# A top-2 expert layer that sends each token through DRAM to its two experts, in blocks of 128 rows

## The chip, the cores and the metric

The kernel runs on one core of a Trainium2 chip. The metric is the device time of one execution in microseconds (us); lower is better. The profile is one execution, recorded by the hardware profiler.

## What is computed

Twelve sublayers are applied to 2048 tokens (2 x 1024) of 128 numbers each, in float32. Each adds its result to `x`, behind a layer norm. The sublayer that is changed, called `moe2` in the kernel, stands in the chain twice, before and after the recurrent layer:

```python
def _swiglu(t, a, b, c):
    return jax.nn.silu(t @ a) * (t @ c) @ b
logits = xt @ gate_w.T
scores = jax.nn.softmax(logits, axis=-1)
topk_w, topk_i = jax.lax.top_k(scores, K)
comb = jnp.zeros((T, E), x.dtype).at[jnp.arange(T)[:, None], topk_i].add(topk_w)
for e in range(E):
    y = y + comb[:, e:e + 1] * _swiglu(xt, w1[e], w2[e], w3[e])
return y + _swiglu(x, sw1, sw2, sw3)
...
x = x + 0.5 * _L2_ffn_ref(_layernorm(x, axis=-1), ...)
```

There are E = 8 experts of which each token uses K = 2. An expert is 128 -> 352 -> 128 wide, the shared one (`sw1`, `sw2`, `sw3`) 128 -> 192 -> 128.

## The kernel before

The whole state stays in SBUF as `xT`, [128 features, 2048 tokens], and in a normed copy `xn`. `build` calls the sublayers one after another; each is one block of five hand-written programs, one for each engine, that are held together by semaphores, and the next sublayer's block begins when this one's has ended. SP issues the loads. A float32 matmul stands in the trace as two PE instructions, here called passes; a transpose as one.

`load_input` loads `xT` and the constants. On the same SP queue it then fills four DRAM buffers for the sublayer `moe1`: `m1_sent` (L203) and `m1_got` (L204), two of each. The first sublayer, `peer`, issues its loads behind them on that queue, among them `pr_gamma`, which its first VectorE instruction (L2131) needs.

`moe2` (L1561) is dense. It norms all tokens into `xn`, takes the logits of the gate with 16 small matmuls (`gate_pe`), and finds the two largest of eight on VectorE in a chain of small steps over [128 tokens, 16 tiles, 8 experts] (L1698 to L1737); in each the semaphore `gate_order` makes the next step wait. The result is a coefficient for every token and expert, zero for all but two. A loop then goes over four chunks of 512 tokens, and in it over the eight experts and the shared one: `up` (L1621, L1622) makes two products for each of three pieces of the hidden width, ScalarE takes the Silu (L1660), VectorE multiplies (L1747), `down` (L1631) goes back to 128 features, four short matmuls (L1637) spread the coefficients over the partitions, VectorE weighs (L1756) and POOL adds into `xT` (L1681).

`moe1` (L1304) is a different expert layer, with one expert of eight for a token and room for 321 tokens in each. It does not use the norm of the other layers: PE turns the tokens into rows with the gate's matrix appended (L1370), the norm and gate follow on row form, and VectorE works out each token's place. POOL then sends 16 tiles of 128 rows to their places in `m1_sent` with one indirect DMA for each tile (L1465), each row with its weight and its token number behind it. SP waits for all of them and loads each expert's rows (L1359). For each expert PE turns the rows (L1390), goes up (L1398) and down (L1408, L1409), VectorE multiplies by the weights (L1489, L1493), and POOL scatters the results to `m1_got` by token number (L1471, three DMAs an expert). When all have landed SP loads them back (L1363), PE turns them (L1425) and VectorE adds them to `xT` (L1556). `build` clears and frees the semaphores of `peer`, `attn0` and `moe1` after their last call (`retire`).

Of the kernel before, what the change touches and what calls it, by code (L numbers as in the profile page):

```python
# [30 lines left out]
(IDENT, MEAN, ONES64, ONES8, TRI, ONES, ROT, DENSEL, MASKN, MASKT, REV, SELH) = range(12)  # L31
NCONST = 12
# [18 lines left out]
AUG = P + E1  # L51

# [9 lines left out]
class Kernel:  # L62


    def __init__(self, nc, dram, top):
# [16 lines left out]
        self.m1_got = [nc.dram_tensor(f"m1_got_{r}", (N, P), F32, kind="Internal").ap() for r in range(2)]  # L82
        self.wg1 = self.sb(top, "wg1", [P, E1])
# [107 lines left out]
def load_input(k):  # L191
    nc = k.nc
    loaded, folded, prepared = k.sem("loaded"), k.sem("folded"), k.sem("prepared")
    with nc.Block() as block:
        @block.sync
        def _(sp):
# [4 lines left out]
            sp.dma_start(k.gate1[:, 0:P], k.dram["centre"]).then_inc(loaded, 16)  # L201
            for r in range(2):
                sp.dma_start(k.m1_sent[r], k.dram["m1_empty"]).then_inc(k.sem("emptied"), 16)  # L203
                sp.dma_start(k.m1_got[r], k.dram["m1_zero"]).then_inc(k.sem("emptied"), 16)  # L204

        @block.vector
        def _(dve):
            dve.wait_ge(loaded, 80)
# [5 lines left out]
            dve.wait_ge(prepared, 4)  # L214

        @block.tensor
        def _(pe):
            pe.wait_ge(loaded, 80)
            nc.tensor.matmul(k.bank[:, 0, 0:E1], k.gate1[:, 0:P], k.wg1[:], start=True, stop=True).then_inc(folded, 1)
# [1084 lines left out]
def moe1(k, L, rep):  # L1304
# [8 lines left out]
    with ExitStack() as ctx:  # L1313
# [32 lines left out]
        with nc.Block() as block:  # L1346
# [111 lines left out]
            def _(pool):  # L1458
                pool.wait_ge(k.sem("emptied"), 64)
# [101 lines left out]
def moe2(k, L, rep):  # L1561
    nc, d = k.nc, k.dram
    s = lambda name: k.sem("m2_" + name)
    FC = len(F2_CHUNKS)
    SH = [P, NT, E2]
    NE2 = E2 + 1
    n0 = rep * NC * NE2
    UPS = E2 * FC + len(SF2_CHUNKS)
    f0 = rep * NC * UPS
    with ExitStack() as ctx:  # L1570
        w1 = k.sb(ctx, "m2_w1", [P, E2 * F2 + SF2])
        w3 = k.sb(ctx, "m2_w3", [P, E2 * F2 + SF2])
        w2 = k.sb(ctx, "m2_w2", [P, UPS, P])
        wg = k.sb(ctx, "m2_wg", [P, E2])
        lg = k.sb(ctx, "m2_lg", SH)
        ex = k.sb(ctx, "m2_ex", SH)
        hot = k.sb(ctx, "m2_hot", SH)
        rest = k.sb(ctx, "m2_rest", SH)
        coef = k.sb(ctx, "m2_coef", SH)
        best = k.sb(ctx, "m2_best", [P, NT, 1])  # L1580
        pick = k.sb(ctx, "m2_pick", [P, NT, 1])
        prob = k.sb(ctx, "m2_prob", [P, NT, 1])
        coefT = k.sb(ctx, "m2_coefT", [4 * E2, NC, P])
        g = k.sb(ctx, "m2_g", [P, 2, CH])
        h = k.sb(ctx, "m2_h", [P, 2, FC, CH])
        cb = k.sb(ctx, "m2_cb", [P, 2, CH])
        wy = k.sb(ctx, "m2_wy", [P, 2, CH])

        def chunks(ex_):

            base = ex_ * F2
            return [(base + lo, w, ex_ * FC + i) for i, (lo, w) in enumerate(F2_CHUNKS if ex_ < E2 else SF2_CHUNKS)]

        with nc.Block() as block:
            @block.sync
            def _(sp):
                sp.dma_start(wg[:], d["m2_wg"]).then_inc(s("gate_loaded"), 16)
                sp.dma_start(w1[:], d["m2_w1"]).then_inc(s("loaded"), 16)
                sp.dma_start(w3[:], d["m2_w3"]).then_inc(s("loaded"), 16)
                sp.dma_start(w2[:].rearrange("p e m -> p (e m)"), d["m2_w2"]).then_inc(s("loaded"), 16)  # L1600

            @block.tensor
            def _(pe):
                norm_pe(k, pe, L)
                pe.wait_ge(k.sem("ln_ready"), norm_ready(L))
                pe.wait_ge(s("gate_loaded"), 16 * (rep + 1))
                gate_pe(k, "m2_", wg, True)
                pe.wait_ge(s("coef"), rep + 1)
                for c in range(NC):
                    mm = nc.tensor.transpose(k.bank[0:4 * E2, 3, c * P:(c + 1) * P],  # L1610
                                             coef[:, 4 * c:4 * c + 4, :].rearrange("p t e -> p (t e)"), k.c(IDENT))
                mm.then_inc(s("coef_turned"), 1)
                pe.wait_ge(s("coefT"), rep + 1)
                pe.wait_ge(s("loaded"), 48 * (rep + 1))


                def up(c, ex_):
                    for lo, w, u in chunks(ex_):
                        m = f0 + c * UPS + u
# [22 lines left out]
                with pe.Fori(0, NC) as c:  # L1642
                    up(c, 0)
                    for ex_ in range(1, NE2):
                        up(c, ex_)
                        down(c, ex_ - 1)
# [721 lines left out]
```

## Time and profile before

| | |
|---|---|
| runs of the kernel before, us | 4224.77, 4230.3, 4232.13 (median 4230.3) |
| profiled execution, us | 4233.0, of which the span from first to last instruction is 4230.9 |
| mean granted TensorE clock | 0.849 of full speed |
| busy: PE, VectorE, ScalarE, POOL | 3329.7, 2327.4, 1597.4, 795.6 us |
| DMA moved | 72.16 MB |

Times in the profile count from the span's start. PE is TensorE's matmuls, PEld its weight loads, DVE is VectorE, ACT ScalarE, SPq the DMA issues of SP. L1234 is a line of the kernel before. A row of a timeline gives start, duration, engine, line, operation, the tensors written and read, their shape, how many instructions are merged in it, and in brackets the idle time of the engine before it with what ended it. The clock is TensorE's, as a share of 2.4 GHz; it has two levels, 1.2 and 2.4 GHz, and a value between them is a mean.

### The profile page before, as it was taken

The numbers are of one execution on the slowest core, as the hardware profiler recorded it, in microseconds if no ns is written. First come the engines' busy times: TensorE is split into PE (matmuls) and PEld (weight loads), VectorE is DVE, ScalarE is ACT, GpSimd is POOL, SyncE is SP. The second block draws the span as 40 slices with busy tenths as digits, with TensorE's granted clock in tenths as the row PEclk, the third lists the DMA queues.
The fourth block names the chain that finished last, engine by engine and source line by source line (L and its number), as shares of the span: only waits on it lengthen the run. The fifth ranks groups of instructions, "written<-read, shape, count | busy, mean of one in ns | idle before, by whom it ended". The sixth has DMA issues, their size and how long they took to land. (4 is left out here: it accounts for less than half of the span.)

```text
span 4230.9 us, 44462 instructions
## 1 busy us (share of the span) xinstructions
PE 3329.7 (79%) x15826; PEld 1753.7 (41%) x15826; DVE 2327.4 (55%) x5795; ACT 1597.4 (38%) x2280; POOL 795.6 (19%) x602
## 2 busy tenths in 40 slices
PE   6777889999987777655657768997599985776777
PEld 4777633333336777422323344443244432222223
DVE  6888656667668887164434313334533334665664
ACT  4544445555546444222323322222122232333334
POOL 2566200000005654430000031110011133000000
PEclk8899999999998899776777878998799985666768
DMA  2000000000000000211110021000000002011000
GB/s 86 1 1 1 20 0 1 0 1 1 1 10 1 1 1 21 70 49 20 16 24 12 13 72 58 0 0 4 25 21 0 0 21 40 12 19 17 12 13 15
DMA packets 44537, 72.16 MB, mean 17 GB/s; under 512 B 13253, under 2 KB 30571, under 8 KB 42404
## 3 DMA queue, kind: packets, MB, share of 16 engines
q1 hardware_dynamic: 41780, 66.04, 6.6%
q0 software_dynamic: 2560, 3.58, 0.3%
q8 instruction: 114, 1.87, 0.2%
q14 instruction: 83, 0.68, 0.1%
HBM read 58.29 MB, written 17.78 MB: 18 GB/s over the span
## 5 line engine op out<-in xcount | busy, mean ns | idle before, releaser
L1993 PE MATMUL banks<-sq,pr_e 128*128 128x128 f32 x4096 | 523.7, 296 | 170.6 <-DVE pr_e L2195 170.6
L1993 PEld LDWEIGHTS banks<-sq,pr_e 128*128 128x128 f32 x4096 | 518.7, 212 | 176.7 <-issue 176.7
L2121 POOL TENSOR_TENSOR pr_pair<-pr_sims 128x1024 f32<-128x1024 f32 x256 | 481.1, 1912 | 350.7 <-DVE pr_e L2195 350.0
L877 PE MATMUL banks<-as_stack 72*128 72x512 bf16 (+3 forms) x768 | 293.3, 423 | 300.8 <-DMA as_stack<-pieces_k 198.7
L1183 DVE TENSOR_REDUCE as_mx<-banks 128x1 f32<-128x512 f32 (+3 forms) x512 | 290.3, 586 | 325.3 <-PE banks L880 251.0
L2087 ACT ACTIVATE banks<-pr_pair,pr_shift 128x1024 f32<-128x1024 f32 x256 | 283.3, 1114 | 329.6 <-DVE pr_e L2195 274.8
L564 ACT ACTIVATE a_e<-banks,a_shift,a_length 128x1024 f32<-128x1024 f32 x256 | 294.3, 1200 | 253.1 <-PE banks L436 253.1
L2195 DVE SCALAR_TENSOR_TENSOR pr_e<-pr_pair,pr_best,banks 128x1024 f32<-128x1024 f32 x256 | 317.8, 1272 | 46.6 <-ACT banks L2087 44.6
L1078 ACT ACTIVATE as_e<-as_clipped 128x1024 f32<-128x1024 f32 (+7 forms) x256 | 171.4, 680 | 323.9 <-DVE as_clipped L1248 323.9
L877 PEld LDWEIGHTS banks<-as_stack 72*128 72x128 bf16 x768 | 83.9, 112 | 495.6 <-DVE as_mx L1183 192.9
L912 PE MATMUL banks<-as_stack 99*128 99x512 bf16 (+3 forms) x768 | 256.1, 399 | 39.4 <-DMA as_stack<-maxima 16.2
L1078 ACT ACTIVATE as_e<-banks 128x1024 f32<-128x1024 f32 (+7 forms) x256 | 160.5, 649 | 325.7 <-PE banks L914 324.8
L1747 DVE TENSOR_TENSOR m_h<-m_g,banks 128x512 f32<-128x512 f32 (+1 forms) x208 | 142.5, 686 | 239.8 <-ACT m_g L1660 239.8
L436 PE MATMUL banks<-a_unit,a_keys 64*128 64x512 f32 x1024 | 257.1, 621 | 15.1 <-ACT a_e L564 13.9
L1248 DVE SCALAR_TENSOR_TENSOR as_clipped<-banks,as_floor 128x1024 f32<-128x1024 f32 (+7 forms) x256 | 189.5, 753 | 132.2 <-PE banks L914 111.1
L449 PE MATMUL banks<-a_e,a_v 128*64 128x512 f32 x1024 | 248.3, 605 | 0.0
L1681 POOL TENSOR_TENSOR xT<-xT,m_wy 128x512 f32<-128x512 f32 x72 | 91.2, 1266 | 769.4 <-DVE m_wy L1756 768.3
L647 DVE TENSOR_TENSOR a_esum<-a_esum,a_e 128x1024 f32<-128x1024 f32 x192 | 222.5, 1215 | 11.7 <-ACT a_e L564 11.7
L1621 PE MATMUL banks<-xn,m_w 128*128 (+1 forms) x416 | 222.2, 616 | 6.1 <-DVE m_h L1747 3.9
L1660 ACT ACTIVATE m_g<-banks 128x512 f32<-128x512 f32 (+1 forms) x208 | 123.5, 595 | 247.5 <-PE banks L1622 247.5
L1622 PE MATMUL banks<-xn,m_w 128*128 (+1 forms) x416 | 214.5, 597 | 0.0
L927 PE MATMUL banks<-as_e,as_v 128*32 128x512 f32 (+3 forms) x1536 | 208.6, 666 | 0.3 <-ACT as_e L1078 0.3
(325 smaller groups left out, 4887.5 us busy)
## 6 DMA issues: line engine op xcount, KB each, us to landing
as_stack<-pieces_q SPq DMA_DIRECT2D x144, 64.0 KB
as_stack<-pieces_k SPq DMA_DIRECT2D x144, 64.0 KB
m_w<-m_w SPq DMA_DIRECT2D x4, 2048.0 KB
m_w<-m_w SPq DMA_DIRECT2D x4, 1504.0 KB, 7.8
m_w<-m_w SPq DMA_DIRECT2D x2, 1664.0 KB, 13.7
m_sent<-m_empty SPq DMA_DIRECT2D x2, 1560.0 KB, 12.6
m_taken<-m_sent SPq DMA_DIRECT2D x16, 195.0 KB, 4.3
m_back<-m_got SPq DMA_DIRECT2D x8, 256.0 KB, 3.8
```

The source lines that it names most:

```text
L436: mm = nc.tensor.matmul(k.bank[:, 2 * h + c, :], keys[rows, it % 2, j * P:(j + 1) * P], unit[rows, it % 2, c * CH:(c + 1) * CH], start=Tru ...
L449: mm = nc.tensor.matmul(k.bank[cols, 4 + c, :], v[:, b * JT + j, p * P + 64 * h:p * P + 64 * h + 64], e[:, n % RING, h, c * CH:(c + 1) * C ...
L564: nc.scalar.activation(e[:, n % RING, h, :], SCORE[h], ACT.Exp, bias=shift[:, head + h:head + h + 1], scale=length[:, it // PAIRS * JT + j ...
L647: vec.tensor_tensor(esum[:, it % 2, h, :], before, e[:, n % RING, h, :], ALU.add).then_inc(s("esum"), 1)
L877: mm = nc.tensor.matmul(k.bank[:, 4 + n % 2, 0:hi - lo], stack[0:TERMS * DH, u, q_of, g, t * P:end], stack[0:TERMS * DH, u, k_of, g, lo:hi ...
L912: nc.tensor.matmul(out[:, lo:(c + 1) * CH], stack[0:MAXROW + PIECES, u, k_of, g, j * P:(j + 1) * P], stack[0:MAXROW + PIECES, u, q_of, g, ...
L1078: nc.scalar.activation(e[:, j % 2 * HG + g, j * P:], x[:, j * P:], ACT.Exp).then_inc(s("exp"), 1)
L1183: vec.tensor_reduce(to, k.bank[:, 4 + n % 2, 0:hi - lo], AX.X, ALU.max).then_inc(s("max"), 1)
L1993: mm = nc.tensor.matmul(k.bank[:, 4 + ec // 4, (ec % 4) * P:(ec % 4 + 1) * P], e[:, u, h, ec * P:(ec + 1) * P], diag[:, u, h, :], start=h ...
L2087: nc.scalar.activation(k.two_banks(2 * (h % 2)), pair[:, h % RING].rearrange("p a b -> p (a b)"), ACT.Exp, bias=shift[:, u, h:h + 1]).then ...
L2121: g.tensor_tensor(pair[:, h % RING], a, b, ALU.add).then_inc(s("pairs"), 1)
L2195: v.scalar_tensor_tensor(out=e[:, u, h, :], in0=pair[:, h % RING].rearrange("p a b -> p (a b)"), scalar=best[:, u, h, TOPK - 1:TOPK], in1= ...
```

## The change

`moe2` is rewritten after the pattern of `moe1`. Tokens are turned into rows with the gate's matrix appended (a second folded matrix, `gate2`), and `moe2` joins the layers that do without the common norm. VectorE finds first and second choice as two separate tables, `each`. Each of the 4096 pairs of token and choice is given a place: an expert's rows begin at a multiple of 128 after those of the experts before it, so that 39 blocks of 128 rows (`BLOCKS`: 32 and up to 7 for partly filled ones) hold all pairs, and each block belongs to one expert, whose number is worked out in `owned`. POOL copies the rows once (`doubled`) and sends 32 tiles. Meanwhile the shared expert is computed for all tokens and added to `xT`. SP loads the blocks in six groups. For each block PE reads the block's expert from `owned` with `value_load` and uses it to pick the slices of `w1`, `w3` and `w2`; the tokens are turned (`turn`), both products taken with the tokens as the stationary operand (`up`), the hidden rows turned (`turn_hidden`) and multiplied (`down`). POOL scatters each block to `m2_got`, which has a row for each pair. At the end SP loads both halves back in eight loads and PE adds the two rows of each token while it turns them. The loops are written out; the four-chunk loop is gone. `load_input` also fills the two `m2_sent` buffers, and the semaphores of `moe2` are retired after its second call. Two constant matrices that nothing reads are dropped, which renumbers the others.

In the diff the gate's steps that are as in `moe1`, the shared expert's three programs and the host's tables are left out.

```diff
+BLOCKS = 2 * N // P + 7
...
+        self.m2_sent = [nc.dram_tensor(f"m2_sent_{r}", (BLOCKS * P, ROW), F32, kind="Internal").ap() for r in range(2)]
+        self.m2_got = [nc.dram_tensor(f"m2_got_{r}", (2 * N, P), F32, kind="Internal").ap() for r in range(2)]
+        self.gate2 = self.sb(top, "gate2", [P, AUG])
+        self.wg2 = self.sb(top, "wg2", [P, E2])
...
+            sp.dma_start(k.wg2[:], k.dram["m2_wg"]).then_inc(loaded, 16)
+            sp.dma_start(k.gate2[:, 0:P], k.dram["centre"]).then_inc(loaded, 16)
             for r in range(2):
                 sp.dma_start(k.m1_sent[r], k.dram["m1_empty"]).then_inc(k.sem("emptied"), 16)
                 sp.dma_start(k.m1_got[r], k.dram["m1_zero"]).then_inc(k.sem("emptied"), 16)
+            for r in range(2):
+                sp.dma_start(k.m2_sent[r], k.dram["m2_empty"]).then_inc(k.sem("emptied"), 16)
...
             def _(sp):
-                sp.dma_start(wg[:], d["m2_wg"]).then_inc(s("gate_loaded"), 16)
+                sp.dma_start(plan[:], d["m2_plan"]).then_inc(s("planned"), 16)
+                with nc.allow_non_contiguous_dma(reason="one id a row"):
+                    sp.dma_start(rows[:, :, :, P + 1:P + 2].rearrange("p z t a -> p (z t) a"), d["m2_ids"].unsqueeze(2))\
+                        .then_inc(s("ids"), 16)
                 sp.dma_start(w1[:], d["m2_w1"]).then_inc(s("loaded"), 16)
                 sp.dma_start(w3[:], d["m2_w3"]).then_inc(s("loaded"), 16)
-                sp.dma_start(w2[:].rearrange("p e m -> p (e m)"), d["m2_w2"]).then_inc(s("loaded"), 16)
+                sp.dma_start(w2[:], d["m2_w2"]).then_inc(s("loaded"), 16)
+                sp.wait_ge(s("sent"), 16 * 2 * NT * (rep + 1))
+                for n, (lo, hi) in enumerate(zip(GROUPED, GROUPED[1:])):
+                    src = sent[lo * P:hi * P, :].rearrange("(j p) c -> p j c", p=P)
+                    sp.dma_start(taken[:, lo:hi, :], src).then_inc(s("taken%d" % n), 16)
+                sp.wait_ge(s("scattered"), 16 * BLOCKS * (rep + 1))
+                for q in range(4):
+                    for z in range(2):
+                        src = got[z * N + q * CH:z * N + (q + 1) * CH, :].rearrange("(t p) c -> p t c", p=P)
+                        sp.dma_start(back[:, z, 4 * q:4 * q + 4, :], src).then_inc(s("back%d" % q), 16)
...
-                norm_pe(k, pe, L)
...
+                pe.wait_ge(s("s_added"), (rep + 1) * NC)
+                pe.wait_ge(s("placed"), rep + 1)
+                pe.wait_ge(s("owned"), rep + 1)
...
+                def turn(b):
+                    if b in GROUPED:
+                        pe.wait_ge(s("taken%d" % GROUPED.index(b)), 16 * (rep + 1))
+                    if b >= 2:
+                        pe.wait_ge(s("xe"), n0 + b - 1)
+                    nc.tensor.transpose(k.bank[:, 4 + b % 2, 0:P], taken[:, b, 0:P], k.c(IDENT)).then_inc(s("turned_in"), 1)
+                def up(b, expert):
+                    pe.wait_ge(s("xe"), n0 + b + 1)
+                    if b >= 2:
+                        pe.wait_ge(s("hidden"), n0 + b - 1)
+                    for i, w in enumerate((w1, w3)):
+                        mm = nc.tensor.matmul(k.bank[:, 2 * (b % 2) + i, 0:F2], xe[:, b % 2, :], w[:, ds(expert * F2, F2)],
+                                              start=True, stop=True)
+                    mm.then_inc(s("up"), 1)
+                def turn_hidden(b):
+                    pe.wait_ge(s("hidden"), n0 + b + 1)
+                    if b >= 1:
+                        pe.wait_ge(s("hT"), n0 + b)
+                    for lo, w in F2_CHUNKS:
+                        mm = nc.tensor.transpose(k.bank[0:w, 6, lo:lo + P], h[:, b % 2, lo:lo + w], k.c(IDENT))
+                    mm.then_inc(s("turned_h"), 1)
+                def down(b, expert):
+                    pe.wait_ge(s("hT"), n0 + b + 1)
+                    if b >= 1:
+                        pe.wait_ge(s("y"), n0 + b)
+                    for i, (lo, w) in enumerate(F2_CHUNKS):
+                        mm = nc.tensor.matmul(k.bank[:, 7, 0:P], hT[0:w, b % 2, lo:lo + P],
+                                              w2[0:w, ds(expert * (FC * P) + i * P, P)], start=i == 0, stop=i == FC - 1)
                     mm.then_inc(s("down"), 1)
...
+                experts = {}
+                turn(0)
+                for b in range(BLOCKS + 2):
+                    if b < BLOCKS:
+                        experts[b] = pe.value_load(owned[0:1, b:b + 1], min_val=0, max_val=E2 - 1)
+                    if b + 1 < BLOCKS:
+                        turn(b + 1)
+                    if b < BLOCKS:
+                        up(b, experts[b])
+                    if 1 <= b <= BLOCKS:
+                        turn_hidden(b - 1)
+                    if b >= 2:
+                        down(b - 2, experts.pop(b - 2))
+                for q in range(4):
+                    pe.wait_ge(s("back%d" % q), 32 * (rep + 1))
+                    for i in range(4):
+                        for z in range(2):
+                            mm = nc.tensor.matmul(k.bank[:, q, i * P:(i + 1) * P], back[:, z, 4 * q + i, :], k.c(IDENT),
+                                                  start=z == 0, stop=z == 1)
+                    mm.then_inc(s("turned_back"), 1)
...
+                n0 = rep * BLOCKS
+                for b in range(BLOCKS + 1):
+                    if b < BLOCKS:
+                        act.wait_ge(s("up"), n0 + b + 1)
+                        if b >= 2:
+                            act.wait_ge(s("hidden"), n0 + b - 1)
+                        nc.scalar.activation(g[:, b % 2, :], k.bank[:, 2 * (b % 2), 0:F2], ACT.Silu).then_inc(s("gated"), 1)
+                    if b >= 1:
+                        act.wait_ge(s("turned_h"), n0 + b)
+                        if b >= 3:
+                            act.wait_ge(s("down"), n0 + b - 2)
+                        lo, w = F2_CHUNKS[-1]
+                        nc.scalar.copy(hT[:, (b - 1) % 2, 0:lo], k.bank[:, 6, 0:lo])
+                        nc.scalar.copy(hT[0:w, (b - 1) % 2, lo:lo + P], k.bank[0:w, 6, lo:lo + P]).then_inc(s("hT"), 1)
...
-                for c in range(NC):
-                    for ex_ in range(NE2):
-                        n = n0 + c * NE2 + ex_
-                        pool.wait_ge(s("weighed"), n + 1)
-                        pool.wait_ge(s("added"), n)
-                        nc.gpsimd.tensor_tensor(k.xT[:, ds(c * CH, CH)], k.xT[:, ds(c * CH, CH)], wy[:, ex_ % 2, :],
-                                                ALU.add).then_inc(s("added"), 1)
-                pool.wait_ge(s("added"), n0 + NC * NE2)
+                for b, w in TB:
+                    pool.wait_ge(s("kept"), rep * NT + PER * b + w)
+                    nc.gpsimd.tensor_copy(rows[:, 1, PER * b:PER * b + w, 0:P], rows[:, 0, PER * b:PER * b + w, 0:P])\
+                        .then_inc(s("doubled"), 1)
+                pool.wait_ge(k.sem("emptied"), 96)
+                pool.wait_ge(s("index"), rep + 1)
+                pool.wait_ge(s("weight"), rep + 1)
+                pool.wait_ge(s("ids"), 16 * (rep + 1))
+                for z in range(2):
+                    if z == 1:
+                        pool.wait_ge(s("doubled"), (rep + 1) * len(TB))
+                    for t in range(NT):
+                        n = z * NT + t
+                        nc.gpsimd.indirect_dma_start(sent, bass.IndirectOffsetOnAxis(ap=index[:, n:n + 1], axis=0),
+                                                     rows[:, z, t, :], None, bounds_check=BLOCKS * P - 1,
+                                                     oob_is_err=False).then_inc(s("sent"), 16)
+                for b in range(BLOCKS):
+                    pool.wait_ge(s("y"), rep * BLOCKS + b + 1)
+                    nc.gpsimd.indirect_dma_start(got, bass.IndirectOffsetOnAxis(ap=taken[:, b, P + 1:P + 2].bitcast(U32), axis=0),
+                                                 y[:, b, :], None, bounds_check=2 * N - 1,
+                                                 oob_is_err=False).then_inc(s("scattered"), 16)
...
+                dve.wait_ge(s("ranks"), rep + 1)
+                rank, total = k.bank[:, 7, 0:P], k.bank[:, 7, P:P + E2]
+                v.tensor_tensor(over[:], total.unsqueeze(2).broadcast_to([P, E2, NT]),
+                                steps_.unsqueeze(1).broadcast_to([P, E2, NT]), ALU.is_gt).then_inc(order, 1)
+                in_order()
+                v.tensor_reduce(blocks[:].rearrange("p a e -> p e a"), over[:], AX.X, ALU.add).then_inc(order, 1)
+                in_order()
+                for i, part in enumerate((strict, upto)):
+                    q = v.tensor_tensor(before[:, i], blocks[:].broadcast_to([P, E2, E2]),
+                                        part.rearrange("p (a e) -> p a e", a=E2), ALU.mult)
+                q.then_inc(order, 1)
+                in_order()
+                v.tensor_reduce(base[:], before[:], AX.X, ALU.add).then_inc(order, 1)
+                in_order()
+                v.scalar_tensor_tensor(out=slot[:], in0=rank.rearrange("p (t e) -> p t e", e=E2), scalar=-1.0,
+                                       in1=base[:, 0].rearrange("p e a -> p a e").broadcast_to(SH), op0=ALU.add,
+                                       op1=ALU.add).then_inc(s("placed"), 1)
+                dve.wait_ge(s("placed"), rep + 1)
+                v.tensor_tensor(at[:], each[:], slot[:].unsqueeze(1).broadcast_to(wide), ALU.mult).then_inc(order, 1)
+                in_order()
+                v.tensor_reduce(place[:], at[:], AX.X, ALU.add).then_inc(order, 1)
+                in_order()
+                v.tensor_copy(index[:], place[:].rearrange("p z t a -> p (z t a)")).then_inc(s("index"), 1)
+                v.tensor_tensor(passed[:], base[0:1, 1].rearrange("p e a -> p a e").broadcast_to([1, BLOCKS, E2]),
+                                numbers[0:1, :].rearrange("p (b e) -> p b e", e=E2), ALU.is_le).then_inc(order, 1)
+                in_order()
+                v.tensor_reduce(owner[:], passed[:], AX.X, ALU.add).then_inc(order, 1)
+                in_order()
+                v.tensor_scalar(owned[:], owner[:].rearrange("p b a -> p (b a)"), float(E2 - 1), None, ALU.min)\
+                    .then_inc(s("owned"), 1)
...
+                def copy_tokens(b):
+                    dve.wait_ge(s("turned_in"), n0 + b + 1)
+                    if b >= 2:
+                        dve.wait_ge(s("up"), n0 + b - 1)
+                    v.tensor_copy(xe[:, b % 2, :], k.bank[:, 4 + b % 2, 0:P]).then_inc(s("xe"), 1)
+                copy_tokens(0)
+                for b in range(BLOCKS + 2):
+                    if b + 1 < BLOCKS:
+                        copy_tokens(b + 1)
+                    if b < BLOCKS:
+                        dve.wait_ge(s("gated"), n0 + b + 1)
+                        if b >= 2:
+                            dve.wait_ge(s("turned_h"), n0 + b - 1)
+                        v.tensor_tensor(h[:, b % 2, :], g[:, b % 2, :], k.bank[:, 2 * (b % 2) + 1, 0:F2], ALU.mult)\
+                            .then_inc(s("hidden"), 1)
+                    if b >= 2:
+                        dve.wait_ge(s("down"), n0 + b - 1)
+                        v.tensor_scalar(y[:, b - 2, :], k.bank[:, 7, 0:P], taken[:, b - 2, P:P + 1], None, ALU.mult)\
+                            .then_inc(s("y"), 1)
+                for q in range(4):
+                    dve.wait_ge(s("turned_back"), rep * 4 + q + 1)
+                    x = k.xT[:, q * CH:(q + 1) * CH]
+                    v.tensor_tensor(x, x, k.bank[:, q, :], ALU.add).then_inc(s("added"), 1)
+                dve.wait_ge(s("added"), rep * 4 + 4)
...
-OWN_NORM = ("moe1",)
-PREFIX = {"peer": "pr_", "attn0": "a0_", "moe1": "m1_"}
+OWN_NORM = ("moe1", "moe2")
+PREFIX = {"peer": "pr_", "attn0": "a0_", "moe1": "m1_", "moe2": "m2_"}
```

## Rows read from the trace of the kernel before

**Rows 1.** Stretches: length, busy PE, PEld, DVE, ACT, POOL, clock, DMA, GB/s.

```profile
2585.30:2896.90 311.60, 311.55 (x880) 142.60 (x880) 95.57 (x139) 84.48 (x139) 43.04 (x34) 0.99 0.00 0
1722.30:1780.60 58.30, 57.44 (x328) 44.47 (x328) 8.91 (x24) 18.00 (x33) 20.21 (x21) 0.95 0.12 34
1794.20:2445.50 651.30, 417.13 (x2336) 186.34 (x2336) 291.33 (x524) 190.97 (x316) 44.34 (x23) 0.74 0.14 23
```

**Rows 2.** Timeline where the two changed layers begin and the next layers begin.

```profile
2556.80 0.35 SPq L1597 DMA_DIRECT2D m_wg<-m_wg  x1
...
2900.09 0.33 SPq L1795 DMA_DIRECT2D dr_w<-dr_w  x1
...
3059.26 0.33 SPq L1597 DMA_DIRECT2D m_wg<-m_wg  x1
...
3407.06 0.33 SPq L250 DMA_DIRECT2D bit_w<-bit_w  x1
```

**Rows 3.** Timeline of the first `moe1`, from its start to the first expert.

```profile
1684.06 3.94 PE L1370 MATMUL banks<-gate,xT 128*128 128x136 f32 x32 [2.01 <-PEq L101]
...
1698.04 1.16 POOL L1465 DMA_INDIRECT m_sent<-m_rows,m_index  x1 [26.97 <-DVE m_index L1541]
...
1717.38 0.97 POOL L1465 DMA_INDIRECT m_sent<-m_rows,m_index  x1 [0.30 <-issue]
...
1722.30 1.30 PE L1390 MATMUL banks<-const,m_taken 128*128 128x128 f32 x6 [27.00 <-DMA m_taken<-m_sent]
...
1723.65 4.42 PE L1398 MATMUL banks<-m_xe,m_w 128*128 128x321 f32 x8
```

**Rows 4.** First `moe2`, VectorE, second choice: first and last of seven steps.

```profile
2579.68 0.29 DVE L1713 SCALAR_TENSOR_TENSOR m_rest<-m_hot,m_lg 128x128 f32<-128x128 f32 x1
...
2581.62 0.29 DVE L1726 TENSOR_TENSOR m_hot<-m_hot,m_rest 128x128 f32<-128x128 f32 x1
```

**Rows 5.** Timeline of the first `moe1`, PE: the third expert and what follows.

```profile
1735.02 2.38 PE L1398 MATMUL banks<-m_xe,m_w 128*128 128x321 f32 x8
...
1738.63 1.16 PE L1408 MATMUL banks<-m_w,m_h 128*128 128x128 f32 x8
...
1739.72 0.48 PE L1409 MATMUL banks<-m_b,const 1*128 1x128 f32 x2
...
1741.84 2.38 PE L1398 MATMUL banks<-m_xe,m_w 128*128 128x321 f32 x8
```

**Rows 6.** Groups of the first `moe1`: instruction, count, busy us, mean ns, idle before.

```profile
L1454 ACT ACTIVATE m_h<-banks,m_b 128x321 f32<-128x321 f32 x32 | 16.7, 529 | 28.6 <-PE banks L1398 28.4
...
L1489 DVE TENSOR_TENSOR m_y<-banks,m_taken 128x256 f32<-128x256 f32 x8 | 3.4, 425 | 44.2 <-PE banks L1409 44.2
```

**Rows 7.** Timeline of the end of the second `moe1`: last product, loads back, sums.

```profile
2541.39 0.34 DVE L1493 TENSOR_SCALAR m_y<-banks,m_taken 65x128 f32<-65x128 f32 x1
...
2547.24 2.01 SPq L1363 DMA_DIRECT2D m_back<-m_got  x4
...
2550.09 1.97 PE L1425 MATMUL banks<-const,m_back 128*128 128x128 f32 x8 [9.08 <-DMA m_back<-m_got]
...
2552.48 1.69 PE L1425 MATMUL banks<-const,m_back 128*128 128x128 f32 x8 [0.42 <-DMA m_back<-m_got]
...
2553.63 1.29 DVE L1556 TENSOR_TENSOR xT<-xT,banks 128x512 f32<-128x512 f32 x2 [0.85 <-PE banks L1425]
```

**Rows 8.** Start of the program: timeline of two instructions, and the first stretch.

```profile
3.39 0.61 SPq L203 DMA_DIRECT2D m_sent<-m_empty  x1
...
26.07 0.15 DVE L2131 TENSOR_SCALAR pr_gamma<-pr_gamma 128x1 f32<-128x1 f32 x1 [16.97 <-DMA pr_gamma<-pr_gamma]
...
0.00:26.30 26.30, 6.55 (x10) 2.83 (x10) 0.86 (x6) 1.28 (x1) 0.20 (x4) 0.84 0.93 327
```

**Rows 9.** DMA issues: size and median us from issue to landing.

```profile
m_wg<-m_wg SPq DMA_DIRECT2D x2, 4.0 KB, 1.9
...
as_nw<-a_nw SPq DMA_DIRECT2D x1, 1.0 KB, 4.8
```

More of the change, by code:

```diff
@@ new lines, in moe2 @@
+        each = k.sb(ctx, "m2_each", [P, 2, NT, E2])
+        at = k.sb(ctx, "m2_at", [P, 2, NT, E2])
+        weigh = k.sb(ctx, "m2_weigh", [P, 2, NT, E2])
+        place = k.sb(ctx, "m2_place", [P, 2, NT, 1])
+        weight = k.sb(ctx, "m2_weight", [P, 2, NT, 1])
+        index = k.sb(ctx, "m2_index", [P, 2 * NT], U32)
+        count = k.sb(ctx, "m2_count", [P, P])
+        over = k.sb(ctx, "m2_over", [P, E2, NT])
+        blocks = k.sb(ctx, "m2_blocks", [P, 1, E2])
+        before = k.sb(ctx, "m2_before", [P, 2, E2, E2])
@@ L1586, in moe2 @@
[L1586 to L1592, printed above, removed]
+        prob = k.sb(ctx, "m2_prob", [P, 1, NT, 1])
+        rstd = k.sb(ctx, "m2_rstd", [P, NT, 1])
+        early = k.sb(ctx, "m2_early", [P, 1])
+        rows = k.sb(ctx, "m2_rows", [P, 2, NT, ROW])
+        taken = k.sb(ctx, "m2_taken", [P, BLOCKS, ROW])
@@ L1594, in moe2, with tokens @@
+        aug = k.gate2
+        later_, same, steps_, strict, upto, numbers = [plan[:, lo:hi] for lo, hi in PLAN_PARTS]
+        def tokens(b, w, lo, hi):
+            return k.bank[:, b, 0:w * AUG].rearrange("p (t n) -> p t n", n=AUG)[:, :, lo:hi]
         with nc.Block() as block:
@@ L1609, in _ @@
+                nc.tensor.matmul(k.bank[:, 7, P:P + E2], count[:], same, start=True, stop=True).then_inc(s("ranks"), 1)
                 for c in range(NC):
[L1610 to L1613, printed above, removed]
+                    pe.wait_ge(s("kept"), rep * NT + NT)
+                    for i in range(TILES):
+                        mm = nc.tensor.transpose(k.bank[:, c, i * P:(i + 1) * P], rows[:, 0, c * TILES + i, 0:P], k.c(IDENT))
+                    mm.then_inc(s("turned_x"), 1)
@@ L1662, in weights @@
-                def weights(c, ex_):
-                    n = n0 + c * NE2 + ex_
-                    act.wait_ge(s("spread"), rep * NC * E2 + c * E2 + ex_ + 1)
-                    act.wait_ge(s("weighed"), n - 1 if ex_ > 1 else n - ex_)
-                    nc.scalar.copy(cb[:, ex_ % 2, :], k.bank[:, 4 + ex_ % 2, :]).then_inc(s("cb"), 1)
-                with act.Fori(0, NC) as c:
-                    gate(c, 0)
-                    for ex_ in range(1, NE2):
-                        gate(c, ex_)
-                        weights(c, ex_ - 1)
+                for b, w in TB:
+                    act.wait_ge(s("turned"), rep * len(TB) + b + 1)
+                    nc.scalar.activation(sq[:, PER * b:PER * b + w, :], tokens(b, w, 0, P), ACT.Square).then_inc(s("square"), 1)
@@ L1762, in _ @@
[L1762 to L1767 removed]
+                v.tensor_tensor(rows[:, :, :, P:P + 1], weight[:], prob[:].broadcast_to([P, 2, NT, 1]), ALU.mult)\
+                    .then_inc(s("weight"), 1)
+                dve.wait_ge(s("planned"), 16 * (rep + 1))
+                dve.wait_ge(s("ranks"), rep + 1)
```

250 lines of the change are left out of this document (144 added, 106 removed).

## The prediction

> **What bounds the kernel now.** I read the stretches first, then the boundaries of the changed layer, then the older expert layer that already works through DRAM. In the stretches the reader is to see that one layer of the changed kind keeps PE busy for 311.55 of 311.6 us at a granted clock of 0.99 [rows 1]: nothing but PE's own work sets its length. The boundaries give the two calls of `moe2`: 2556.80 to 2900.09 is 343.3 us, 3059.26 to 3407.06 is 347.8 us, together 691.1 us [rows 2], a sixth of the span. In that stretch every token goes through all eight experts. PE at its faster level (2.4 GHz; the clock row says 0.99) can only be made shorter by giving it less to do, and two experts of eight is a quarter of the work. What the change pays for that is seen in `moe1`, which routes tokens by the same calls: gate, indirect sends, loads, work, indirect scatters, loads back.
>
> **The new `moe2`, stage by stage**, from the layer's first instruction; `moe1` is the yardstick.
>
> *Gate to first send.* `moe1` begins at 1684.06 and POOL's first send starts at 1698.04: 14.0 us [rows 3]. The new layer has the second choice on top: seven VectorE steps (L1713 to L1726) that go from 2579.68 to 2581.62+0.29, 2.2 us [rows 4]. By the diff the placing then has nine small steps for six, two of them twice as wide (256 columns; 0.425 us for that size, [rows 6]), at the same 0.32 us a step: 1.2 us more; weights and sums add about 0.6, part of it under PE's two rank matmuls. 14.0+2.2+1.2+0.6 = 18.0. The six POOL copies into the second half of `rows` run while VectorE is still placing, and cost nothing while VectorE is later; without that cover they would cost at most six steps of POOL, some 4 us.
>
> *Sends.* POOL's sends follow each other at (1717.38-1698.04)/15 = 1.29 us, and the first transpose on PE comes 1722.30-1698.04 = 24.3 us after the first send with 16 sends [rows 3]. With 32 sends: 24.3+16x1.29 = 44.9. The first block is turned at 18.0+44.9 = 62.9 us. The shared expert is now done in this time: four chunks of eight up and four down passes, 48 passes of 512 columns. The old expert loop has 880 passes in 311.55 us [rows 1], 256 of them the short ones that spread weights (0.136 each, below), which leaves (311.55-34.8)/624 = 0.44 for one of 512 columns: about 21 us and its hand-offs; it starts at about 18 us and even at half the clock fits before 62.9. Uncovered it would cost those 21 us.
>
> *Blocks.* 39 of them (4096 rows of 128 plus 7), whatever the gate picks. One expert of `moe1` takes PE 1741.84-1735.02 = 6.82 us for 8 up passes of 321 columns, 30 down passes and 3 transposes [rows 5]. A down pass is (1739.72-1738.63)/8 = 0.136 us; a pass that is bound by its weight load is 3.94/32 = 0.123 [rows 3]; so an up pass is (6.82-30x0.136-3x0.123)/8 = 0.296. A new block has 4 up passes of 352 columns (0.296x352/321 = 0.325), 6 down passes and 4 transposes: 1.30+0.82+0.49 = 2.61 us. ScalarE (a Silu of 352 columns and two copies: 0.53 for 321 columns [rows 6], some 1.3 us) and VectorE (three steps under 0.5 us) stay under that, POOL's scatter (1.29) too; the loop works on block b+1, b, b-1 and b-2 at once, so that their chain of some 1.5 us from `up` to `turn_hidden` lies under PE's other groups.
>
> *The number read on PE.* No row shows PE reading a number out of SBUF and using it as an address. It stands ahead of each block's work in PE's program, so everything PE does next is queued behind it. From below it costs nothing, if PE's sequencer has already issued passes that the array is still working on. From above I take the landing of a 4 KB load, 1.9 us [rows 9], as the slowest small fetch of its kind. Nearest are instructions that read a few numbers and form addresses: an issue on SP's queue, 0.61 us [rows 8], and one indirect send on POOL, 0.97 us [rows 3]. I take 0.8, their middle, wholly exposed: 3.41 us a block, 39x3.41 = 133.0 us. The Trainium skill (DMA: Bandwidth & Descriptors, section Latency and other measured facts) gives a floor of about 600 ns for a `tensor_load`; with that as the whole cost the time below would be an estimate of 3982 us, and no row here tests it yet.
>
> *Cold start and drain.* PE waits before the first block; `moe1` does as well, and its first 8 up passes take 4.42 us against 2.38 later [rows 3, 5]: +2.0. The last block has its Silu, product, turn, copies and down passes alone: about 3 us.
>
> *The way back.* In the second `moe1` the last product ends at 2541.73, with three scatters still to issue, and the load back is issued at 2547.24; with one scatter to issue that is 5.5-2x1.29 = 2.9. Two of the four loads are in by 2550.09, 2.85 us on, the third by 2552.48 at the latest, so that a 256 KB load takes some 1.2 us [rows 7]. There are now eight, two for each quarter: the first pair by 4.05 us, the last by 4.05+3x2.4 = 11.25. Sums through PE take 16 passes a quarter instead of four transposes; `moe1` has its four at 1.97 us for eight, 0.22 each, at the slower clock [rows 7], which gives 3.5 a quarter and 4.05+4x3.5 = 18.1; at the full clock the loads set it, 13.2. With the last add 0.7 and the next layer 0.5: 2.9+1.2+13.2 = 17.3 to 22.2. I take 20.
>
> *Sum.* 62.9+2.0+133.0+3+20 = 220.9 us for each call, 441.8 for both, against 691.1: 249.3 less.
>
> **What it costs elsewhere.** `load_input` fills two more DRAM buffers, 39x128 rows of 520 bytes each, 5.19 MB together, on SP's queue ahead of the first layer's weights. VectorE's first work in that layer waits for `pr_gamma`, 512 bytes that were issued behind the old fills, until 26.07 us, 16.97 us of idling [rows 8]; in that stretch the DMA engines are 0.93 busy at 327 GB/s [rows 8]. 5.19 MB at that pace are 15.9 us that nothing hides: everything in the first layer waits for this. The two small loads for the folded gate lie under it. Clearing `moe2`'s semaphores at the end: 2554.92 to 2556.80 is 1.9 us between layers after the second `moe1`, which does the same [rows 2, 7], against 0.5 without: 1.4. Net: 249.3-15.9-1.4 = 232.0.
>
> The profiled execution took 4233.0 us for a span of 4230.9, and the median of the runs is 4230.3, so the same subtraction serves all: 4230.3-232.0 = **3998 us**.
>
> **Rivals.** *PE's clock falls.* The block loop has a short pause in each block. In the attention layer, where PE is busy 417 of 651 us, the granted clock is 0.74 [rows 1], a mean between 1.2 and 2.4 GHz; against it, the dense experts of `moe1` hold 0.95. At 0.74 a block's 2.61 becomes 3.53, 78x0.92 = 72 us: 4070. At 1.2 GHz throughout it is 78x2.61 = 204: 4202. The Trainium skill (TensorE: Matmul & The Clock Gate, section A second HAM failure mode) says that a PE which idles briefly between its groups of matmuls can swing between the two levels; the attention layer's 0.74 agrees.
>
> *The read is hidden.* PE still has issued passes to work on when its sequencer reads. Then a block is 2.61: 78x0.8 = 62 less, 3936. For it: PE goes from group to group without a gap in `moe1` [rows 5]; against: a block's passes are short.
>
> *The read is slow (the other side).* The net gain is used up at 232.0/78 = 2.97 us more a block, a read of 3.8 us. A load of 1 KB elsewhere landed only after 4.8 us [rows 9]; at that price 78x4.0 = 312 more: 4310, slower than before. Against it: no work on PE shows such a pause, and no other transfer is large then.
>
> *The sends are slower.* The second half of the sends takes its rows from a copy that POOL has just written. If each of these 16 took twice as long, the two calls lose 2x16x1.29 = 41: 4039. Against it: the same instruction with the same row size runs at an even 1.29 [rows 3].
>
> **How the numbers follow.** Forecast (read exposed by 0.3 to 1.9, full clock) 0.52, hidden read 0.20, falling clock 0.18, slower sends 0.05, slow read 0.05. Bounds: hidden read with the short way back and a fill that is partly covered gives 3936-5-3 = 3928; a read of 1.9 with the long way back 3998+78x1.1+4 = 4088, and the milder clock case lies inside. The range is 3926 to 4108, which leaves out the hard clock case and the slow read. About 0.2% (8 us) is what a measurement here can tell from no change. Every case but the slow read is faster: 0.94 faster, 0.01 the same, 0.05 slower.
>
> **What would show it.** In the profile after: each `moe2` some 221 us long; first send about 18 us in, 32 sends over 41 us; first block at 63; blocks 3.4 us apart with a gap on PE that is put down to its own sequencer or issue, no wait for ScalarE or VectorE; clock above 0.9 in the blocks; the first layer's VectorE starting at about 42 instead of 26 us. It is wrong if blocks come over 4.5 us apart, if the shared expert ends after the first block's load, or if the start does not move.

## The result, and the profile after

The changed kernel takes 3916.2 us (median; 3908.0 to 3918.1) against 4227.5 for the kernel before on the same chip: ratio 0.926, 95% interval 0.924 to 0.928. That is 311 us less, where 232 were forecast, and 10 us below the range. The profiled execution took 3916.9 us, span 3915.1.

The boundaries of the changed layer, on SP's queue (start, duration, line; compare [rows 2]), and the start of the program on VectorE (compare [rows 8]):

```profile
42.62 0.15 DVE L2321 TENSOR_SCALAR pr_gamma<-pr_gamma 128x1 f32<-128x1 f32 x1 [33.04 <-DMA pr_gamma<-pr_gamma]
...
2572.66 0.35 SPq L1637 DMA_DIRECT2D m_plan<-m_plan  x1
...
2746.63 0.34 SPq L1985 DMA_DIRECT2D dr_w<-dr_w  x1
...
2907.66 0.33 SPq L1637 DMA_DIRECT2D m_plan<-m_plan  x1
...
3084.50 0.34 SPq L264 DMA_DIRECT2D bit_w<-bit_w  x1
```

The two calls are 174.0 and 176.8 us long, 340.3 less together than in [rows 2]. The first layer starts 16.55 us later, and at the first `moe2` 15.9 of that are left.

Inside the first call, the timeline: first and last send, the load of the blocks, the first turn, the last product, the load back, the sums on PE, the last add. The bracket is the engine's idle time before, and what ended it.

```profile
2591.30 1.01 POOL L1813 DMA_INDIRECT m_sent<-m_rows,m_index  x1 [4.77 <-DVE m_index L1912]
...
2630.88 0.97 POOL L1813 DMA_INDIRECT m_sent<-m_rows,m_index  x1 [0.30 <-issue]
...
2633.20 5.90 SPq L1647 DMA_DIRECT2D m_taken<-m_sent  x6
2635.05 0.44 PE L1705 MATMUL banks<-const,m_taken 128*128 128x128 f32 x1 [19.91 <-DMA m_taken<-m_sent]
...
2729.63 0.35 DVE L1953 TENSOR_SCALAR m_y<-banks,m_taken 128x128 f32<-128x128 f32 x1 [1.22 <-PE banks L1729]
...
2732.88 5.88 SPq L1652 DMA_DIRECT2D m_back<-m_got  x8
2736.60 8.82 PE L1750 MATMUL banks<-const,m_back 128*128 128x128 f32 x64 [7.01 <-DMA m_back<-m_got]
...
2745.45 0.69 DVE L1958 TENSOR_TENSOR xT<-xT,banks 128x512 f32<-128x512 f32 x1 [1.10 <-PE banks L1750]
```

One block on PE (turn, up, turn of the hidden rows, down) and the first turn of the next:

```profile
2659.87 0.28 PE L1705 MATMUL banks<-const,m_taken 128*128 128x128 f32 x1
2659.99 1.35 PE L1712 MATMUL banks<-m_w,m_xe 128*128 x4
2661.17 0.49 PE L1721 MATMUL banks<-const,m_h 128*128 128x128 f32 x3
2661.50 0.83 PE L1729 MATMUL banks<-m_w,m_hT 128*128 x6
2662.17 0.28 PE L1705 MATMUL banks<-const,m_taken 128*128 128x128 f32 x1
```

The turns are 2.30 us apart here, 2.294 in the mean from the seventh to the last; no bracket stands behind any row, so PE never waits. The stretches of the first call (length, then busy PE, PEld, DVE, ACT, POOL, clock, DMA, GB/s; compare [rows 1]) say the same: from 2645 on PE is busy for 82.19 of 82.30 us at a granted clock of 1.00. The 10 us before that run at 0.73 while the blocks are still being loaded.

```profile
2635.05:2645.00 9.95, 8.76 (x33) 5.90 (x34) 3.08 (x9) 2.23 (x7) 0.00 (x0) 0.73 0.97 251
2645.00:2727.30 82.30, 82.19 (x503) 65.18 (x502) 37.47 (x106) 32.04 (x109) 34.93 (x36) 1.00 0.09 26
```

The read itself can be seen, on the sequencer that feeds PE's weight loads. This is one read, in a window of 1.9 us (count, shortest/median/longest in ns, first and last start):

```profile
L1737 PEldq TENSOR_LOAD <-m_owned x1: 303/303/303, 2665.6 to 2665.6; - x1
L1737 PEldq FUSED_REGOPS  x1: 151/151/151, 2666.0 to 2666.0; - x1
L1737 PEldq SEQ_ASSERT  x1: 18/18/18, 2666.2 to 2666.2; - x1
```

In the program it stands between the down passes of one block and the turn of another. That turn runs on PE at 2666.76; the read has started at 2665.6, 1.2 us earlier, while PE still has the passes of the block before to work on.

What sets the moment of the read is a wait of the sequencer. Ahead of a block's down passes (`down`) it waits for `y` of the block before, which VectorE makes from that block's down passes; the read stands behind the passes that follow this wait. VectorE's step and the wait:

```profile
2664.66 0.35 DVE L1953 TENSOR_SCALAR m_y<-banks,m_taken 128x128 f32<-128x128 f32 x1
...
L1727 PEldq EVENT_SEMAPHORE  x1: 51/51/51, 2665.1 to 2665.1; - x1
```

VectorE is done at 2665.01 and the sequencer goes on some 0.04 us later, in this block as in the 37 others of the call that have such a wait. So the sequencer is held up in every block, and yet the passes that it has issued by the time of the read last until the next turn.

Term by term (call 1 / call 2, us): first send 18.6 (forecast 18.0); first turn 62.4 / 61.0 (62.9); 39 blocks 39x2.294 = 89.5 (133.0); what is left between the first turn and the end of the last product, 5.5 / 5.9 (cold start and drain, 5.0); way back 16.7 / 18.8 (20); clearing the semaphores after the second call 1.6 (1.4), which is 2.13 from the last add to the next layer less the 0.49 after the first call. Only the blocks are far off.

### The profile page after: what moved, and what is told of

The parts are those of the page before. It is cut to its first block and busy times, and to the rows that moved or that the text cites. A ratio compares the mean times of both kernels' runs of the same rounds, so it can differ in the third digit from the quotient of the medians.

```text
span 3915.1 us, 43442 instructions
## 1 busy us (share of the span) xinstructions
PE 2939.1 (75%) x15328; PEld 1642.7 (42%) x15328; DVE 2237.4 (57%) x5802; ACT 1519.8 (39%) x2292; POOL 848.0 (22%) x684
## 5 line engine op out<-in xcount | busy, mean ns | idle before, releaser
L450 PE MATMUL banks<-a_unit,a_keys 64*128 64x512 f32 x1024 | 254.4, 615 | 15.4 <-ACT a_e L578 14.2
L2298 POOL COPY pr_xs<-xn 128x128 f32<-128x128 f32 x32 | 9.1, 289 | 847.0 <-DVE xn L184 840.4
L450 PEld LDWEIGHTS banks<-a_unit,a_keys 64*128 64x128 f32 x1024 | 88.4, 186 | 173.7 <-ACT a_e L578 87.3
L926 PEld LDWEIGHTS banks<-as_stack 99*128 99x128 bf16 x768 | 74.6, 112 | 203.0 <-issue 103.9
L665 DVE RECIPROCAL std<-banks 128x512 f32<-128x512 f32 x32 | 107.2, 3352 | 86.9 <-PE banks L475 86.9
L1138 POOL TENSOR_TENSOR as_later<-as_later,as_v 128x128 f32<-128x128 f32 x56 | 25.5, 455 | 549.4 <-PE banks L950 545.5
```

Source lines behind the costliest of these rows:

```text
L450: mm = nc.tensor.matmul(k.bank[:, 2 * h + c, :], keys[rows, it % 2, j * P:(j + 1) * P], unit[rows, it % 2, c * CH:(c + 1) * CH], start=Tru ...
L926: nc.tensor.matmul(out[:, lo:(c + 1) * CH], stack[0:MAXROW + PIECES, u, k_of, g, j * P:(j + 1) * P], stack[0:MAXROW + PIECES, u, q_of, g, ...
```

## Experiments

**Is the read hidden, or cheap?** Two theories fit the trace: the read costs what it seems to, but under passes that PE has not finished; or it is next to nothing wherever it stands. A third is the forecast's: it is exposed, and the passes are shorter still.

`static_expert`:
```
-experts[b] = pe.value_load(owned[0:1, b:b + 1], min_val=0, max_val=E2 - 1)
+experts[b] = b * E2 // BLOCKS
```


> Leaves out the 78 reads on PE: block b takes the weights of expert 8b/39, rounded down, whatever the gate picked (so the output is another one); everything else is as in the changed kernel. Theory (the read lies under passes that were issued before it): blocks stay 2.295 us apart and the time stays at 3916 +-8 us. Rival, my forecast's way (the read is exposed, and the passes are still shorter than they look): blocks come 0.3 us or more closer together, 78 of them at least 23 us, so 3893 or less. Rival that the read is next to nothing wherever it stands: 3916 too, and the two drain runs tell it from the theory.

Measured 3912.3 us, ratio 0.926 (0.924 to 0.928), blocks 2.294 us apart. The register steps that make addresses of the number go with the read. Without all of this nothing gets shorter: none of it is exposed.

`reads_x2` and `reads_x4` (range(4)):
```
+for _ in range(2):
     experts[b] = pe.value_load(...)
```


> Each block's number is read twice in a row. In the trace of the changed kernel one read on PE's sequencer is 0.302 us for the load, 0.151 for the register step and 0.018 for the range check, and with the gaps between them some 0.65 from the first start to the last end. Theory (hidden while the sequencer still runs ahead of the array): a second read takes another 0.65 of that lead, so the time rises by anything from 0 (lead left over) to 78x0.65 = 51 us (none left): 3916 to 3967; the blocks' distance says how much lead there was. Rival (the read is next to nothing): 3916 +-8 and blocks at 2.295.

Measured 3932.0 us, ratio 0.931 (0.929 to 0.933); blocks 2.48 apart. On the sequencer one read starts 0.65 us after the other, and a block grows by 0.19: the second read fits only in part, and some 0.46 us were to spare.

> Each block's number is read four times in a row: about 2.6 us of reading on PE's sequencer in each block, more than the 2.295 us that the array needs. Theory (hidden only as long as the sequencer is ahead): the blocks are now set by the sequencer, at least 2.6+0.2 (its other register steps) = 2.8 us apart, 78x0.5 = 39 us more, and up to 3x0.65 = 1.95 a block, 152 us more: 3955 to 4068, with gaps on PE in every block. Rival (the read is next to nothing): 3916 +-8.

Measured 4016.8 us, ratio 0.952 (0.948 to 0.955); blocks 3.665 apart. PE from one block to the next:

```profile
2700.87 0.33 PE L1705 MATMUL banks<-const,m_taken 128*128 128x128 f32 x1 [0.98 <-issue]
...
2702.72 0.83 PE L1729 MATMUL banks<-m_w,m_hT 128*128 x6
2704.47 0.33 PE L1705 MATMUL banks<-const,m_taken 128*128 128x128 f32 x1 [0.92 <-issue]
```

and the stretch around them (columns as above):

```profile
2650.00:2765.00 115.00, 84.93 (x442) 60.77 (x443) 35.77 (x94) 27.60 (x94) 30.70 (x32) 1.00 0.05 17
```

"issue" is PE waiting for its own sequencer, as the forecast expected it of a single read. The wait for `y` no longer holds the sequencer up; again VectorE's step and the wait:

```profile
2699.93 0.35 DVE L1954 TENSOR_SCALAR m_y<-banks,m_taken 128x128 f32<-128x128 f32 x1
...
L1727 PEldq EVENT_SEMAPHORE  x1: 51/51/51, 2701.4 to 2701.4; - x1
```

The sequencer gets there 1.1 us after VectorE is done, so here its own steps set the pace: four reads of 0.65 us and some 1.07 us of other steps. With one read that makes 1.7 us a block, an estimate, against the array's 2.294. With two it would be 2.37, still close to the array's time, but 2.48 were measured, and in 31 of 38 blocks of the first call of `reads_x2` the wait for `y` still holds the sequencer up. So it is not the sequencer's own time alone that counts, but also when it may begin to read.

`drain_read`, and `drain_static`, the same wait without the read:
```
+if b >= 3:
+    pe.wait_ge(s("down"), n0 + b - 2)
 experts[b] = pe.value_load(...)          # drain_static: b * E2 // BLOCKS
```


> From the fourth block on, PE waits for its own last down pass before it reads the number, so that no issued pass is left to cover the read. It pays for that wait and for the read. Theory: the read is then wholly exposed, 0.6 to 0.85 us on each of 72 blocks, 43 to 61 us above drain_static; against the changed kernel 48 to 86 us more (the wait itself costs 0.1 to 0.35 a block): 3964 to 4002. Rival (the read is next to nothing): the same time as drain_static within 8 us.

> The same wait as drain_read, but no read: the expert is 8b/39 rounded down (another output). It is the yardstick for drain_read. Both theories expect the wait alone: the semaphore's way back and the first passes' issue, 0.1 to 0.35 us on 72 blocks, 7 to 25 us above the changed kernel: 3923 to 3941.

Measured 3992.6 us, ratio 0.945 (0.942 to 0.947), and 3935.5 us, ratio 0.931 (0.929 to 0.934). The blocks are 3.388 and 2.579 us apart: 0.81 us for a read with nothing to hide under, together with the register steps that use its number, and 72x0.81 = 58 us, where the two times differ by 57. PE in `drain_read`:

```profile
2681.22 0.83 PE L1729 MATMUL banks<-m_w,m_hT 128*128 x6
2682.75 0.32 PE L1705 MATMUL banks<-const,m_taken 128*128 128x128 f32 x1 [0.69 <-PE banks L1729]
```

and its stretch:

```profile
2645.00:2750.00 105.00, 83.05 (x434) 59.65 (x434) 35.44 (x94) 27.47 (x93) 30.07 (x31) 1.00 0.06 17
```

The bracket puts PE's idle time down to its own last down pass, but `drain_static` has the same wait, and there no row on PE has a bracket: it is the read behind the wait. So the theory that the read is cheap falls, and the one that it is hidden stands.

**Why the passes were over-sized.** 

> moe1 leaves out its bias passes (one row deep, L1423 in the trace of the changed kernel), 48 in each of two calls; the output lacks that bias. My forecast took a down pass at 0.136 us from a row that stands beside these, and counted the bias passes at the same price. Theory (a bias pass takes some 0.205, by the distance of 0.41 for two, a down pass 0.11 to 0.125, which is why the yardstick was too large): 96x0.205 = 19.7 us less, 3896 +-8. Rival (a bias pass costs what the others cost, 0.136): 13.1 less, 3903 +-8. Told apart above all by the length of a moe1 expert in the trace.

```
-mm = nc.tensor.matmul(out, k.c(ONES)[0:1, 0:w], b2[:, e_ * P:(e_ + 1) * P], start=False, stop=True)
```

Measured 3892.5 us, ratio 0.921 (0.919 to 0.923). One expert on PE:

```profile
1757.73 2.38 PE L1412 MATMUL banks<-m_xe,m_w 128*128 128x321 f32 x8
1759.95 2.82 PE L1422 MATMUL banks<-m_w,m_h 128*128 128x128 f32 x24
1762.60 0.44 PE L1404 MATMUL banks<-const,m_taken 128*128 128x128 f32 x3
1762.88 2.38 PE L1412 MATMUL banks<-m_xe,m_w 128*128 128x321 f32 x8
```

The end of the expert that begins at 1741.84 in [rows 5], in the kernel before, is the start of the next one:

```profile
1748.67 2.38 PE L1398 MATMUL banks<-m_xe,m_w 128*128 128x321 f32 x8
```

An expert takes 5.15 us instead of 6.83, 0.28 for each of six bias passes: more than either theory had. The two `moe1` stages are 12.1 and 11.1 us shorter. What is left is a clean yardstick: up (1759.95-1757.73)/8 = 0.278, down (1762.60-1759.95)/24 = 0.110, a turn 0.28/3 = 0.093.

> moe1's bias passes stay, but 128 rows deep: the bias vector is copied to all partitions by its load and the ones row becomes the matrix of 1/128 that the kernel already holds. Same result, same number of passes. Without these passes a moe1 expert went from 6.83 to 5.15 us, 0.28 for each of six. Theory (they are slow because they are one row deep; a deep one costs the 0.11 of a down pass): an expert at about 5.8 us, 16 experts x 6 x 0.17 = 16 us less, 3900 +-8. Rival (the change of operands between the groups costs this, whatever the depth): an expert at 6.8 and 3916 +-8.

```
-b2 = k.sb(ctx, "m1_b2", [1, E1 * P])
+b2 = k.sb(ctx, "m1_b2", [P, E1 * P])
-sp.dma_start(b2[:], d["m1_b2"])
+sp.dma_start(b2[:], d["m1_b2"].broadcast_to([P, E1 * P]))
-k.c(ONES)[0:1, 0:w], b2[:, ...]
+k.c(MEAN)[:, 0:w], b2[:, ...]
```

```profile
1757.49 2.38 PE L1412 MATMUL banks<-m_xe,m_w 128*128 128x321 f32 x8
1759.71 1.05 PE L1422 MATMUL banks<-m_w,m_h 128*128 128x128 f32 x8
1760.60 0.39 PE L1423 MATMUL banks<-m_b,const 128*128 128x128 f32 x2
1760.82 1.06 PE L1422 MATMUL banks<-m_w,m_h 128*128 128x128 f32 x8
...
1763.31 2.38 PE L1412 MATMUL banks<-m_xe,m_w 128*128 128x321 f32 x8
```

An expert takes 5.82 us, a bias pass 0.11: the depth of one row is what made them slow. The two `moe1` stages together are 206.3 us long, against 221.3 in the changed kernel. The time is 3902.9 us, ratio 0.9245 (0.9219 to 0.9271); the interval overlaps that of the unedited kernel beside it, so this gain is shown in the stages and not in the whole.

**The start.** `fills_late` and `fills_late_all`:
```
 sp.dma_start(up[:]..., d["pr_up"]).then_inc(s("up_loaded"), 16)        # peer, last of its loads
+if rep == 0:
+    for r in range(2):
+        sp.dma_start(k.m2_sent[r], k.dram["m2_empty"]).then_inc(k.sem("emptied"), 16)
+        # fills_late_all: k.m1_sent[r] and k.m1_got[r] as well; both leave load_input
```


> The two new fills of 2535 KB are issued after the first layer's own loads instead of ahead of them; nothing is left out. Theory (the fills held up the first layer alone, 5.19 MB at 326 GB/s): VectorE's first step in the first layer starts at about 26 instead of 42.6 us and the time falls by 15.9: 3900 +-8. Rival (the bytes have to go at some time, and the first layer's work pays for them in any case): 3916 +-8.

> As fills_late, and the four older fills of moe1 (2x1560 KB and 2x1024 KB, 5.29 MB) go behind the first layer's loads too; nothing is left out. Theory: at the same 326 GB/s another 16.2 us, VectorE's first step in the first layer at about 10 us, 32 us below the changed kernel: 3884 +-8. Rival (another load or the first layer's own chain sets the start by then, the 1 MB of input above all): no more than half of it, 3892 or above.

Measured 3895.3 us, ratio 0.922 (0.920 to 0.924), and 3882.4 us, ratio 0.919 (0.917 to 0.922). VectorE's first step in `fills_late`:

```profile
27.31 0.15 DVE L2322 TENSOR_SCALAR pr_gamma<-pr_gamma 128x1 f32<-128x1 f32 x1 [17.71 <-DMA pr_gamma<-pr_gamma]
```

and in `fills_late_all`:

```profile
16.08 0.15 DVE L2321 TENSOR_SCALAR pr_gamma<-pr_gamma 128x1 f32<-128x1 f32 x1 [6.53 <-DMA pr_gamma<-pr_gamma]
```

The layer after the first begins at 477.65 and 462.67 instead of 493.09 us: 15.4 and 30.4 less. In the other traces with the fills in front it begins between 489.88 and 492.26, so the gain is 12 to 15 and 27 to 30 us, nearly what the bytes cost at the pace of the forecast (15.9 and 32.1). VectorE's first step in `fills_late_all` was expected at about 10 us and comes at 16.08; what holds it there was not tried. The time of `fills_late` itself fell by 21, 5 more than its cause: see the next run.

**Both, beside the unedited kernel.** 

> The changed kernel itself, unedited, as the yardstick of the two beside it and for how far the layers that the change does not touch vary from run to run: 3916 +-8; the two small attention layers between 640 and 655 and between 712 and 723 us, as in the profiles so far, each moeblock call of the changed layer 174 to 177 us.

> bias_deep and fills_late_all together; nothing is left out. Theory: both savings add, since one lies at the start and the other in the two moe1 layers: 3882-16 = 3866 +-8. By the rival of bias_deep: 3882 +-8.

The unedited kernel took 3917.4 us, ratio 0.926 (0.923 to 0.929), and `best` 3878.5 us, ratio 0.918 (0.916 to 0.920): the shortest of all, below the changed kernel, but 12 us above its forecast and only 4 below `fills_late_all`, whose interval overlaps its own. In its trace the saving at the start is whole (next layer at 461.66), and 12.5 of the 15.0 us in `moe1` are there (102.9 and 105.9 us). Why the time is not lower still is open; a layer that no edit touches varies by more than what is missing. The first small attention layer in the trace of `after_again`, outside what was expected:

```profile
1807.32:2470.90 663.58, 427.03 (x2336) 189.09 (x2336) 291.31 (x524) 191.41 (x316) 44.35 (x23) 0.72 0.14 22
```

and in that of `static_expert`:

```profile
1807.33:2448.89 641.56, 402.56 (x2336) 176.44 (x2336) 290.81 (x524) 191.45 (x316) 44.38 (x23) 0.76 0.14 23
```

The same 2336 passes at a granted clock of 0.72 or 0.76 make 22 us.

## Why the prediction was wrong

- **The stage that falls, the quarter of the work, and the full clock in the blocks**: right. The blocks run at 1.00.
- **Gate, sends, shared expert**: right; the first turn comes at 62.4 and 61.0 us against 62.9, and PE has been idle for 19.9 us by then, so the shared expert is covered.
- **The number read on PE: this step failed.** "I take 0.8, their middle, wholly exposed: 3.41 us a block". The size came out close, 0.81 by the two drain runs, which is luck: it was the middle of two prices from other queues. The exposure was wrong: all of it lies under passes that were already issued. That is 78x0.8 = 62.4 us. The argument against the hidden read, "a block's passes are short", missed what decides it: not how short a pass is, but how much work PE has left when the read begins. That is 1.2 us here, of which the read takes some 0.6; and the sequencer's own steps, some 1.7 us a block with the read, stay below the array's 2.294. The Trainium skill (Advanced Engine Details and Errata, section Sequencer Loop) says that the sequencer pushes engine instructions into a queue, where they wait for what they need, and executes control instructions itself; the trace agrees, with the read starting 1.2 us ahead of the turn that follows it.
- **PE's work in a block, 2.61 us: mis-sized.** It is 2.294, 78x0.316 = 24.6 us less. The forecast read 0.136 for a down pass from eight that stand beside one-row bias passes [rows 5] and gave the bias passes the same price, so that the up passes, which take the rest of the sum, came out at 0.296 as well, against 0.278. With the clean yardstick of `no_bias` the same sum is 4x0.278x352/321+6x0.110+4x0.093 = 2.25.
- **Way back**: 20 forecast, 16.7 and 18.8 measured, 4.5 us in both calls; the second is inside the 17.3 to 22.2 given, the first just below.
- **Start**: right; 15.9 us, and `fills_late` gives them back.
- **The rivals**: the hidden read was among them, at 3936 us and 0.20; it had the right mechanism, and the same 2.61 us carried its time too high. The range started at 3926 because every case used that one work term. A falling clock did not come, not even with PE idle in each block: `reads_x4` has PE busy for 84.93 of 115 us and `drain_read` for 83.05 of 105, both at a granted clock of 1.00. The rule of the Trainium skill (TensorE: Matmul & The Clock Gate, section A second HAM failure mode) does not show in these stretches; the attention layer's 0.72 to 0.76 is still all that speaks for it here.

Together: the two read and work terms are 87.0 us, the way back 4.5, the other terms of the layer 0.9, so that the two calls saved 340.3 where 247.9 was forecast with the clearing. Of that, 15.9 went at the start, and 8.7 in layers that are not touched: 1.9 between the two calls (the layer there takes 157.6 to 161.6 us in the traces of the study), and 6.8 after the second, most of it in the last attention layer (722 us against 715; 712 to 722 in the other traces of the study). That is the spread of this layer between runs and is not put down to the change.

## What to carry to other kernels

A register read in front of a group of passes costs PE nothing here, because the passes that are issued ahead of it last longer than the read. Before calling a read exposed, look for the last wait of the sequencer ahead of it and add up the passes that are issued between the two; then see that the sequencer's own time for a group stays below the array's. A wait on the very last pass ahead of the read leaves no cover, as in `drain_read`. A yardstick for a pass is taken from a run of equal passes with nothing else between, and its size belongs into the range as well as the mechanism. Bytes that are needed late don't belong ahead of the first layer's loads on the same queue.

## What the runs showed of the hardware

One read of a number on PE is 0.30 us for the load, 0.15 for the register step and 0.02 for the range check; in a row of reads one starts 0.65 us after the other, and with nothing to cover it a read and the steps that use its number cost 0.81 us a block. The Trainium skill (DMA: Bandwidth & Descriptors, section Latency and other measured facts) gives a floor of about 600 ns for a `tensor_load`; the load alone is 0.30 us here, half of that, and the measurement decides; 0.65 is reached only with the two steps behind it and the gaps between them. As long as the read is covered, none of these figures enters the time.

In `moe1` a bias pass that is one row deep adds 0.28 us to an expert, and one that is 128 rows deep 0.11. The Trainium skill (TensorE: Matmul & The Clock Gate, section Why this matters for your kernels) has a matmul 32 rows deep take as long as one 128 deep. No run here has 32 rows; for one row in float32 the two differ by 0.17 us, and the measurement decides. Whether it is the weight load or the single moving row was not tried apart.
